# Normalising every probability tile of a two-layer attention kernel on GpSimd

**Trace summary.** The page is one execution under the profiler, slowest core; times in us unless marked ns, Lnnn a source line. Parts: engine busy times, 40 slices in busy tenths (PEclk is TensorE's granted clock), DMA queues, the critical chain, the costliest instruction groups (busy, mean ns, idle before and its releaser), DMA issues.

```text
span 2990.7 us, 48898 instructions
## 1 busy us (share of the span) xinstructions
PE 2850.0 (95%) x15460; PEld 2375.1 (79%) x15460; DVE 2009.8 (67%) x3128; ACT 1963.6 (66%) x3306; POOL 1166.1 (39%) x665
## 2 busy tenths in 40 slices
PE   6999999999999999999999999999999999999988
PEld 5778878788887888878788787887878878788867
DVE  3876766757667586775767667676675766757653
ACT  3875766757667576765757667676675766757653
POOL 2543333434344343443434334333343433434332
PEclk8999999999999999999999999999999999999999
DMA  3220212102121120211202121021210212102000
GB/s 92 62 52 15 54 40 68 40 16 54 40 68 39 35 55 25 62 40 51 57 14 56 39 68 40 15 54 40 68 40 16 54 40 69 40 28 58 15 29 15
DMA packets 45930, 131.80 MB, mean 44 GB/s; under 512 B 8752, under 2 KB 10800, under 8 KB 45616
## 3 DMA queue, kind: packets, MB, share of 16 engines
q1 hardware_dynamic: 45616, 127.96, 16.5%
HBM read 35.66 MB, written 16.78 MB: 18 GB/s over the span
## 4 chain that ended last, share of the span: by engine, by line
PE 80%; issue 7%; ACT 6%; DVE 4%; DMA 1%; SPq 1%; ACTq 0%; POOL 0%; DVEq 0%
PE ring L470 38%; PE tbank L621 17%; PE acc L470 12%; PE acc L655 7%; PE acc L653 6%; ACT probs L700 2%; ACT probs L706 1%; DVE negmax L961 1%; ACT k_hh L692 1%; ACT pt_hi L692 1%; DVE x_stage L935 1%; DVE pt_lo L856 1%; DMA q_st<-o_f 1%; ACT og_hi L692 1%; DMA k_ll<-k_ll 1%
## 5 line engine op out<-in xcount | busy, mean ns | idle before, releaser
L1010 POOL TENSOR_TENSOR probs<-probs,rden 128x1024 f32<-128x1024 f32 x480 | 916.1, 1910 | 1474.3 <-DVE rden L967 1474.3
L692 ACT ACTIVATE pt_hi<-tbank 128x512 fp32r<-128x512 f32 x1280 | 699.1, 597 | 618.3 <-PE tbank L621 614.6
L856 DVE TENSOR_TENSOR pt_lo<-tbank,pt_hi 128x512 fp32r<-128x512 f32 x1280 | 819.1, 681 | 300.5 <-ACT pt_hi L692 293.7
L961 DVE TENSOR_REDUCE negmax<-ring 128x1 f32<-128x1024 f32 x640 | 777.9, 1216 | 146.1 <-PE ring L470 123.1
L700 ACT ACTIVATE probs<-ring,negmax 128x1024 f32<-128x1024 f32 x640 | 716.4, 1119 | 82.1 <-DVE negmax L961 78.1
L621 PE MATMUL tbank<-ident,probs 128*128 128x128 f32 x5120 | 682.3, 276 | 45.4 <-DVE pt_lo L856 39.9
L621 PEld LDWEIGHTS tbank<-ident,probs 128*128 128x128 f32 x5120 | 594.2, 142 | 161.3 <-DVE pt_lo L856 77.2
L470 PE MATMUL ring<-k_hh,q_st 128*128 128x512 f32 x1024 | 442.4, 432 | 43.1 <-ACT probs L700 35.2
L470 PE MATMUL ring<-k_ll,q_st 128*128 128x512 f32 x1024 | 404.8, 395 | 0.0
L655 PE MATMUL acc<-pt_lo,v_st 128*128 128x512 f32 x1024 | 402.4, 393 | 0.0
L653 PE MATMUL acc<-pt_hi,v_st 128*128 128x512 f32 x1024 | 400.3, 391 | 0.0
(11 more groups left out here) (105 smaller groups left out, 3633.3 us busy)
## 6 DMA issues: line engine op xcount, KB each, us to landing
k_hh<-k_hh SPq DMA_DIRECT2D x96, 256.0 KB, 2.9
k_ll<-k_ll SPq DMA_DIRECT2D x96, 256.0 KB, 4.3
resid<-in_x_dram SPq DMA_DIRECT2D x32, 512.0 KB, 4.4
out_dram<-resid SPq DMA_DIRECT2D x64, 256.0 KB, 2.2
x_stage<-in_x_dram SPq DMA_DIRECT2D x31, 512.0 KB, 3.3
q_st<-q_st SPq DMA_DIRECT2D x32, 256.0 KB, 3.6
q_st<-o_f SPq DMA_DIRECT2D x32, 256.0 KB, 3.9
q_st<-x_stage SPq DMA_DIRECT2D x32, 256.0 KB, 3.3
```

The source lines that it names most:

```text
L692: return nc.scalar.activation(dst, src, ACT.Identity, **kw)
L856: return nc.vector.tensor_tensor(dst, src, hi.bitcast(F32), ALU.subtract)
L961: nc.vector.tensor_reduce(negmax[:, b:b + 1], ring[ring_of(at, tile)][:, :], axis=AX.X, op=ALU.max, negate=True).then_inc(max_done, 1)
L1010: pool.tensor_tensor(probs[:, b, :], probs[:, b, :], rden[:, b:b + 1].to_broadcast([P, HW]), ALU.mult).then_inc(norm_pool, 1)
```

**Old kernel.**

| | before |
|---|---|
| median of 3 runs | 2989.81 us |
| span of the profiled execution | 2990.7 us |
| TensorE busy | 2850.0 us (95%) |
| VectorE busy | 2009.8 us (67%) |
| ScalarE busy | 1963.6 us (66%) |
| GpSimd busy | 1166.1 us (39%) |
| mean granted TensorE clock | 0.986 |

**Computes.**

```python
# x: (16, 256, 32, 32); tokens N = 1024, channels C = 256
# layer 0: attention with 4 heads of 64
qkv = xt @ Wp.T + bp                      # xt: tokens x channels
attn = softmax(einsum('bihd,bjhd->bijh', q, k) * D_K ** -0.5, axis=2)   # over j
res = einsum('bijh,bjhd->bihd', attn, v).reshape(B, N, 256) @ Wo.T + bo
x = res + xt
# layer 1: group norm (8 groups), attention with one head of 256
h = group_norm(x, norm_w, norm_b)
q, k, v = split(einsum('oc,bchw->bohw', qkv_w, h))
attn = softmax(einsum('bnc,bcm->bnm', q, k) * C ** -0.5, axis=-1)
out = x + einsum('oc,bchw->bohw', proj_w, attn @ v) + proj_b
```

**Patch.** GpSimd normalises all four tiles of every unit, as a product with the reciprocal that is broadcast along the row. ScalarE's normalisation is gone. The transposes wait on one semaphore, for the fourth tile, in place of two. The order of the other work on each engine is as before.

```diff
-POOL_NORM = (0, 1, 2)
...
-    "norm_act": order_of(lambda k: [t for t in norm_order(k) if t[1] not in POOL_NORM]),
-    "norm_pool": order_of(lambda k: [t for t in norm_order(k) if t[1] in POOL_NORM]),
+    "norm_done": order_of(norm_order),
...
-                    pe.wait_ge(norm_act, at.of_tile("norm_act", (u, IT - 1, 0)))
-                    pe.wait_ge(norm_pool, at.of_tile("norm_pool", (u, max(POOL_NORM), 0)))
+                    pe.wait_ge(norm_done, at.of_tile("norm_done", (u, IT - 1, 0)))
...
-            def normalise(tile):
-                b = buf(*tile[:2])
-                act.wait_ge(rden_done, at.of("rden_done", tile))
-                nc.scalar.activation(probs[:, b, :], probs[:, b, :], ACT.Copy,
-                                     scale=rden[:, b:b + 1]).then_inc(norm_act, 1)
...
-                tile = norm_tile(kind, s)
-                if tile and tile[1] not in POOL_NORM:
-                    normalise(tile)
                 tile = softmax_tile(kind, s)
                 if tile:
                     exponent(tile)
...
                 tile = norm_tile(kind, s)
-                if tile and tile[1] in POOL_NORM:
+                if tile:
                     b = buf(*tile[:2])
                     pool.wait_ge(rden_done, at.of("rden_done", tile))
-                    pool.tensor_tensor(probs[:, b, :], probs[:, b, :], rden[:, b:b + 1].to_broadcast([P, HW]), ALU.mult).then_inc(norm_pool, 1)
+                    pool.tensor_tensor(probs[:, b, :], probs[:, b, :], rden[:, b:b + 1].to_broadcast([P, HW]), ALU.mult).then_inc(norm_done, 1)
```

More of the change, by code:

```diff
@@ L319, in build_program @@
         max_done, exp_done, rden_done = S["max_done"], S["exp_done"], S["rden_done"]
-        norm_act, norm_pool = S["norm_act"], S["norm_pool"]
+        norm_done = S["norm_done"]
         hi_done, lo_done, acc_lower, acc_done = S["hi_done"], S["lo_done"], S["acc_lower"], S["acc_done"]
```

**Effect.** About level: a run takes 0.27% less time than it did.

The kernel after takes 2986.13 us (median of 20 runs, 2981.12 to 2990.63), the kernel before 2992.40 us in as many runs (2977.80 to 3007.23): ratio 0.9973, 95% interval 0.9961 to 0.9986. It is a little faster, by about 6 us, where about 6 us slower was forecast. The profiled execution has a span of 2983.0 us at a mean granted TensorE clock of 0.992; before it was 2990.7 us at 0.986.

A forecast was written before the change was run, and what follows sets the result against it. The prediction took TensorE, busy for 95% of the span, to bound the kernel. It set 24 us of new waits against 18 us recovered, about 6 us slower net, and stated 2994 us, range 2976 to 3010 us.

The forecast's parts named there:

- the silent one: Whole kernel: the TensorE clock stays as it was; assumed without being stated, no size given.
- the instruction sum: Whole run: 24 us of new TensorE waits against 18 us recovered, net about 6 us slower.
- The waits for GpSimd in the two bare slots: Fourth tile's product ends after the next transposes were due: TensorE waits 0.8 and 0.7 us more, 24 us over 16 images.
- What the following slots give back: Slots after the two bare ones lose their stretch from 2.7 to about 3.0 us: 0.6 us per image regained.
- What other slots gain from the earlier exponential: Score products stop waiting for a late exponential where it follows a normalisation: 0.5 us per image regained.
- That GpSimd would not fall behind elsewhere: Further units stay on time despite GpSimd's subtractions; if not, and following slots recover nothing, about 3018 us; chance of slower 0.26.

**Why the prediction was wrong.**

Each image passes 40 slots, in each of which TensorE transposes one tile; the transposes of four tiles, a unit, wait until the fourth is normalised in the slot before. The prediction weighed what TensorE waits for against what ScalarE gets back, and found about 6 us more time at a clock that stays as it was (on 2989.81 us that makes 2996, and not the 2994 stated). The measured time fell by 6 us (ratio 0.9973, 0.9961 to 0.9986).

**The step that failed is the silent one: that the TensorE clock would be the same.** The main cause of the measured gain is that TensorE ran less often at its low level: 13 stretches of 3.4 us at 1.2 GHz in the 15 images of the loop before and 5 after; 8 fewer at about 1.6 us each are 13 us. They follow two gaps of TensorE in an image, one in slot 0 ahead of its scores and one ahead of slot 22's transposes. When both gaps were filled with products by zero, in both kernels, no low stretch was left in either loop, and the kernel after took 2983.48 us against 2979.88 us: the change itself costs 3.6 us. So the direction of the instruction sum was right, and the clock turned the sign. The mean granted clock of single runs agrees: it is 0.981 to 0.989 in 57 runs of the kernel before and 0.988 to 0.992 in 20 after, and where it is 0.988 or 0.989 the times overlap, 2985.94 to 2994.18 us in six runs before and 2986.11 to 2990.63 us in four after.

**How the change moved the clock.** Before, 7 images had a low stretch behind slot 0 and 6 of these one at slot 22 as well (about 184.2 us instead of 180.9; the prediction's rows were read in such an image); after, 5 had the first and none the second. The gaps did not shrink: they are 2.14 and 1.75 us long in an image before and 2.28 and 1.75 us in one after. What changed is the time between them. The change makes slots 0, 3, 11 and 20 longer and slots 7, 15 and 19 shorter, in sum about 1 us more over slots 0 to 21. From the end of the first gap to the end of the second, images with a stretch behind slot 0 have 85.6 us before and 86.2 us after, those without 84.5 and 85.0 us. That the displacement empties slot 22, with ScalarE's work as it was, is shown on the kernel before: six transposes repeated between the gaps left no stretch there and 2996.61 us, and the same six behind both gaps left 5 and took 3006.96 us. Lengthening the image by two transposes behind the gaps did not help (3001.83 us). That the first stretch brings about the second, by delaying the image by about 1.1 us, fits the kernel before but is not shown in general: with the reciprocal of the fourth tile taken ahead of VectorE's maximum in the kernel after, 5 of 6 stretches at slot 22 came in images without one behind slot 0. Filling the gap of slot 0 alone would have tested it. Which images are hit behind slot 0 was not explained, and counts were read from one trace of each kernel. The section on the HAM clock gate in the Trainium skill's page "TensorE: Matmul & The Clock Gate" says that the clock is throttled unless activity releases it, and that the monitor runs on, untouched by the kernel's start. The traces agree as far as they go: filled gaps took the 13 stretches away, and the same gap is hit in some images and not in others.

**The waits for GpSimd in the two bare slots**, 3 and 11, which hold nothing else that would give the fourth tile time, were forecast as 0.8 and 0.7 us, 24 us in all (1053.9 against 1053.16 makes 0.7 for the first, too). This was right: these slots became 0.69 and 0.67 us longer, and TensorE's waits for GpSimd in the 15 images of the loop are 22.3 us in 30, where 1.5 us per image make 22.5. With those two tiles of an image alone on GpSimd, and the two gaps filled, the kernel took 2993.95 us, 14.1 us more than with every fourth tile on ScalarE.

**What the following slots give back** was forecast as 0.6 us per image, as ScalarE is free earlier, and came to 0.2: slots 4 and 12 went from 2.88 to 2.78 us. What else held them was not traced.

**What other slots gain from the earlier exponential** was put at 0.5 us per image. It was 1.8 us: slots 7, 15, 19 and 23 fell by 0.24, 0.43, 0.41 and 0.69 us. But 0.8 us of it was lost in slots 20 and 0, which grew by 0.41 and 0.42. In slot 20 the end of the chain of the group norm stays where it was: the transposes of slot 21 begin 18.6 us behind those of slot 17 in both kernels. The low total of TensorE's waits for exponentials hid the gain, since matmuls that are held up count as busy: TensorE is busy throughout slot 7 in both kernels, for 5.87 and 5.63 us.

**That GpSimd would not fall behind elsewhere**, which the prediction kept out of its sum and named as the way to a worse time, was right for the loop and not for the prologue. There it takes three normalisations on end behind a subtraction, and TensorE waits 1.8 us twice; timeline of the kernel after:

```profile
83.57 2.36 POOL L1018 TENSOR_TENSOR chan_lo<-x_stage,chan_hi 128x1024 fp32r<-128x1024 f32 x1 [2.59 <-ACT chan_hi L689]
...
85.89 5.59 POOL L998 TENSOR_TENSOR probs<-probs,rden 128x1024 f32<-128x1024 f32 x3
...
89.69 1.60 PE L618 MATMUL tbank<-ident,probs 128*128 128x128 f32 x8 [1.83 <-POOL probs L998]
```

From the first transpose to the loop, the prologue takes 65.1 us before and 70.6 us after, with a low stretch in the latter. In the kernel after with filled gaps, where no low stretch falls into it, it takes 69.0 us, so 3.9 us more. Together with 0.2 us in each of 15 images that is 7 us by the slots, where the pair with filled gaps measured 3.6; in the pair's traces the loop is 2.1 us longer and the prologue only 2.3 us, as a low stretch fell into the prologue of the kernel before with filled gaps (66.7 us).

**What to carry to other kernels.**

Decide by the engine that finishes last in each slot, not by the average load: here GpSimd's slower product is free in eight of ten units, and costs 0.7 us in each of the two without slack. Leaving the fourth tiles of those two units and of the prologue on ScalarE gave 2971.66 us, and with TensorE's gaps filled 2958.38 us, against 2998 us. Before a gain or loss of under 1% is put down to instructions, compare the granted clock of both traces place by place, and fill the gaps in both kernels to take the clock out of the comparison.

**What was not expected of the hardware.**

Work added to TensorE can cost nothing or even gain: products by zero in two gaps made the kernel before 17 us faster, and 10 us of transposes in the right slot left its time unchanged (ratio 1.0000, 0.9986 to 1.0014). Low stretches of 3.4 us followed gaps of TensorE no longer than 1.75 us, in a kernel where it is busy for 95% of the span, and whether the second of two gaps was followed by one went with the time between them: 6 of 15 images with 90.1 us from slot 0 to slot 22, none with 90.9. The spread of the runs went with the clock as well: 2978 to 3007 us before (20 runs), 2978 to 2983 us with the gaps filled (6 runs). GpSimd's product did not slow down with its larger load (1910 ns before, 1906 after), nor did VectorE's subtractions next to it (681 and 682 ns on average).
